# Transposing the routed activations with the DMA engines instead of TensorE, one tile later

## The edit

For tiles 8 to 29, g is no longer transposed by TensorE. ScalarE copies g into two planes of 16-bit halves (`part_g`) and issues a DMA transpose of the two planes from its own queue; one pass of its loop later it joins the transposed halves into a 32-bit gT in SBUF and casts that to gT_hi (`join_g`). VectorE makes gT_lo of tile t-1 after the routing of tile t, and finishes tile t-1 then. TensorE does the LoRA product of tile t-2 behind matmul 14 of tile t's projection, one tile later than before. At the end of the kernel the transposes and LoRA products of the last three tiles are placed anew among the base matmuls of the last tile. Tiles 0 to 7, 30 and 31 keep the transpose on TensorE.

```diff
+    BY_DMA = range(EARLY, TILES - 2)
...
             def hi_gT(t, ps):
-                act.wait_ge(gT_mm, t + 1)
+                act.wait_ge(gT_mm, t + 1 if t < EARLY else t + 1 - len(BY_DMA))
                 nc.scalar.copy(gT_hi[:, t % 2, :], ps).then_inc(gT_hi_done, 1)
+            def part_g(t):
+                p, n = t % 2, t - EARLY + 1
+                act.wait_ge(g_done, t + 1)
+                nc.scalar.copy(g_parts[:, p, :, :], g[:, p, :].bitcast(U16).rearrange("p (n h) -> p h n", h=2)).then_inc(parted, 1)
+                act.wait_ge(parted, n)
+                act.dma_start_transpose(gT_parts[:, p, :, :], g_parts[:, p, :, :].rearrange("p h n -> p (h n)")).then_inc(gT_in, 16)
+            def join_g(t):
+                p, n = t % 2, t - EARLY + 1
+                act.wait_ge(gT_in, 16 * n)
+                nc.scalar.copy(gT[:, p, :].bitcast(U16).rearrange("p (n h) -> p h n", h=2), gT_parts[:, p, :, :]).then_inc(joined, 1)
+                act.wait_ge(joined, n)
+                nc.scalar.copy(gT_hi[:, p, :], gT[:, p, :]).then_inc(gT_hi_done, 1)
...                                  # ScalarE's loop, behind hi_y(t + 2)
-                if t < LAST:
+                if t - 1 in BY_DMA:
+                    join_g(t - 1)
+                if t in BY_DMA:
+                    part_g(t)
+                elif t < LAST:
                     hi_gT(t, ps_gT(t))
...                                  # VectorE's loop, behind route(t) and lo_y(t + 2)
-                lo_gT(t, ps_gT(t))
+                if t not in BY_DMA:
+                    lo_gT(t, ps_gT(t))
+                if t - 1 in BY_DMA:
+                    lo_gT(t - 1, gT[:, (t - 1) % 2, :])
...
-                finish(t)
+                if t not in BY_DMA:
+                    finish(t)
+                if t - 1 in BY_DMA:
+                    finish(t - 1)
             route(LAST - 1, ps_out(LAST - 1)[:, :, BH:HALF], route_scratch(ps_out(LAST - 1)[:, 1, :], HALF))
+            lo_gT(LAST - 2, gT[:, (LAST - 2) % 2, :])
             route(LAST, ps_small_last, route_scratch(ps_y_all[:, LAST % 2, :], 384),
                   in_gap=lambda: lo_gT(LAST - 1, ps_gT(LAST - 1)))
+            finish(LAST - 2)
...                                  # TensorE's loop
-                project(t, 0, TRANSPOSE_AT)
-                transpose_g(t - 1, ps_gT(t - 1))
-                project(t, TRANSPOSE_AT, LORA_AT)
-                if t == 1:
-                    pe.wait_ge(lb_lo_done, 1)
-                lora_out(t - 1)
-                project(t, LORA_AT, 6 * C).then_inc(proj_mm, 1)
+                if t - 1 not in BY_DMA:
+                    ...              # as before
+                else:
+                    project(t, 0, LATE_LORA_AT)     # LATE_LORA_AT = 14
+                    if t - 2 in BY_DMA:
+                        lora_out(t - 2)
+                    project(t, LATE_LORA_AT, 6 * C).then_inc(proj_mm, 1)
...                                  # TensorE's end
-            base(0, 8)
+            base(0, 2)
             transpose_g(LAST - 1, ps_gT(LAST - 1))
-            base(8, 14)
+            base(2, 6)
+            lora_out(LAST - 2)
+            base(6, 9)
+            transpose_g(LAST, ps_gT_last, start=True)
             lora_out(LAST - 1)
-            transpose_g(LAST, ps_gT_last, start=True)
-            base(14, 6 * C)
+            base(9, 6 * C)
```

More of the change, by code:

```diff
@@ L7 @@
 F32R = mybir.dt.float32r
+U16 = mybir.dt.uint16
 ALU = mybir.AluOpType
@@ L33, in adaln_ffn_program @@
     LAST = TILES - 1
-    TRANSPOSE_AT, LORA_AT = 12, 20
+    TRANSPOSE_AT, LORA_AT, LATE_LORA_AT = 12, 20, 14
     BUFS = 3
+    BY_DMA = range(EARLY, TILES - 2)
     def out_buffer(t):
@@ L87, in adaln_ffn_program @@
         g = sb("g", [P, 2, ER])
+        g_parts = sb("g_parts", [P, 2, 2, ER], U16)
+        gT_parts = sb("gT_parts", [P, 2, 2, P], U16)
+        gT = sb("gT", [P, 2, P])
         gT_hi = sb("gT_hi", [P, 2, P], F32R)
@@ L149, in adaln_ffn_program @@
         proj_mm, g_done, gT_mm, gT_hi_done, gT_lo_done = (sem(n) for n in ("proj_mm", "g_done", "gT_mm", "gT_hi_done", "gT_lo_done"))
+        parted, gT_in, joined = sem("parted"), sem("gT_in"), sem("joined")
         z_done, zs_done, cs_done, tau_done, wgt_done = (sem(n) for n in ("z_done", "zs_done", "cs_done", "tau_done", "wgt_done"))
@@ L535, in _ @@
                     pe.wait_ge(out_done, last_in_buffer(t) + 1)
-                project(t, 0, TRANSPOSE_AT)
-                transpose_g(t - 1, ps_gT(t - 1))
-                project(t, TRANSPOSE_AT, LORA_AT)
-                if t == 1:
-                    pe.wait_ge(lb_lo_done, 1)
-                lora_out(t - 1)
-                project(t, LORA_AT, 6 * C).then_inc(proj_mm, 1)
+                if t - 1 not in BY_DMA:
+                    project(t, 0, TRANSPOSE_AT)
+                    transpose_g(t - 1, ps_gT(t - 1))
+                    project(t, TRANSPOSE_AT, LORA_AT)
+                    if t == 1:
+                        pe.wait_ge(lb_lo_done, 1)
+                    lora_out(t - 1)
+                    project(t, LORA_AT, 6 * C).then_inc(proj_mm, 1)
+                else:
[3 more added lines that the diff above has]
+                    project(t, LATE_LORA_AT, 6 * C).then_inc(proj_mm, 1)
                 if t + 2 == EARLY:
```

## What the kernel has to compute

```python
def cond(x, embedding):                       # a channel mix per sample
    h = gelu(gelu(embedding @ W0 + b0) @ W1 + b1)
    att = softmax(h @ W2 + b2)
    agg_w = einsum('bk,koi->boi', att, weight[..., 0])
    return einsum('boi,bih->boh', agg_w, x) + (att @ bias_k)[:, :, None]

def ffn(x):                                   # base projection + routed LoRA
    base_out = einsum('bsd,od->bso', x, W_base) + b_base
    weights = sparsemax(einsum('bsd,ed->bse', x, W_router) + b_router)
    h = einsum('bsd,edr->bser', x, lora_A)
    return base_out + einsum('bser,bse,ero->bso', h, weights, lora_B)

out = x + ffn(cond(x, cond_128))
```

## The kernel as it stood

| | before |
|---|---|
| median of 3 runs (lowest to highest) | 186.52 us (186.14 to 186.87) |
| the profiled execution's own time | 186.46 us |
| its span | 184.6 us |
| PE busy | 180.1 us (98%) |
| DVE busy | 107.8 us (58%) |
| ACT busy | 60.0 us (32%) |
| POOL busy | 95.1 us (52%) |
| granted TensorE clock | 1.0 of full speed |
| mean of one split of gT on DVE (L372) | 292 ns |
| mean of one cast of gT on ACT (L258) | 265 ns |

### Its profile

The page is one execution under the profiler, slowest core; times in us unless marked ns, Lnnn a source line. Parts: engine busy times, 40 slices in busy tenths (PEclk is TensorE's granted clock), DMA queues, the critical chain, the costliest instruction groups (busy, mean ns, idle before and its releaser), DMA issues.

```text
span 184.6 us, 3417 instructions
## 1 busy us (share of the span) xinstructions
PE 180.1 (98%) x1288; PEld 176.0 (95%) x1288; DVE 107.8 (58%) x386; ACT 60.0 (32%) x125; POOL 95.1 (52%) x81
## 2 busy tenths in 40 slices
PE   7999999999999999999999999999999999999993
PEld 6688999999999999999999999999999999999992
DVE  2587877765645546656454466554545665545473
ACT  3855455431331333213313332133233322322320
POOL 8595944445554434455544444555444455554453
PEclk9999999999999999999999999999999999999999
DMA  6989999311110111111001111110011111100113
GB/s 173 378 302 399 388 387 387 111 57 57 57 44 16 57 59 60 57 59 60 36 21 57 60 57 57 57 60 30 27 60 59 57 57 60 57 24 33 60 57 114
DMA packets 10543, 19.42 MB, mean 105 GB/s; under 512 B 1176, under 2 KB 1688, under 8 KB 10528
## 3 DMA queue, kind: packets, MB, share of 16 engines
q1 hardware_dynamic: 10528, 19.21, 28.3%
HBM read 10.82 MB, written 8.39 MB: 104 GB/s over the span
## 4 chain that ended last, share of the span: by engine, by line
PE 96%; POOL 1%; POOLq 1%; ACT 0%; issue 0%; DVE 0%; DVEq 0%
PE ps_o L499 58%; PE ps_y L484 15%; PE ps_o L510 11%; PE ps_o L446 3%; PE ps_o L505 2%; PE ps_o L440 1%; PE ps_o L472 1%; POOLq L45 1%; POOL xs L207 1%; PE ps_y L552 1%; PE ps_o L525 1%; PE ps_o L480 1%; PE ps_o L560 1%; PE ps_y L454 0%; PE ps_y L457 0%; ACT ab_row L253 0%
## 5 line engine op out<-in xcount | busy, mean ns | idle before, releaser
L207 POOL TENSOR_TENSOR xs<-xs,ab_row 128x512 f32<-128x512 f32 x32 | 41.2, 1288 | 77.4 <-ACT ab_row L253 77.4
L499 PE MATMUL ps_o<-proj_hi,y_hi 128*128 128x324 f32 x240 | 60.3, 333 | 0.0
L499 PE MATMUL ps_o<-proj_lo,y_hi 128*128 128x324 f32 x240 | 55.3, 312 | 0.0
L499 PE MATMUL ps_o<-proj_hi,y_lo 128*128 128x324 f32 x240 | 55.1, 310 | 0.0
L210 POOL TENSOR_TENSOR xs<-xs,b_base 128x512 f32<-128x512 f32 x32 | 41.0, 1282 | 4.6
L405 DVE TENSOR_TENSOR xs<-ps_o,xs 128x512 f32<-128x512 f32 x31 | 21.4, 691 | 36.9 <-PE ps_o L510 36.9
L244 ACT CAST y_hi<-ps_y 128x512 fp32r<-128x512 f32 x31 | 18.2, 586 | 70.2 <-PE ps_y L484 70.2
L499 PEld LDWEIGHTS ps_o<-proj_hi,y_lo 128*128 128x128 f32 x240 | 40.6, 188 | 0.0
L499 PEld LDWEIGHTS ps_o<-proj_lo,y_hi 128*128 128x128 f32 x240 | 39.4, 188 | 0.0
L499 PEld LDWEIGHTS ps_o<-proj_hi,y_hi 128*128 128x128 f32 x240 | 38.2, 189 | 0.2
L484 PE MATMUL ps_y<-mixm,xs 128*128 128x128 f32 x248 | 32.7, 275 | 0.0
(11 more groups left out here) (96 smaller groups left out, 152.7 us busy)
## 6 DMA issues: line engine op xcount, KB each, us to landing
xs<-x_in_dram SPq DMA_DIRECT2D x32, 256.0 KB, 8.9
out_dram<-xs SPq DMA_DIRECT2D x31, 256.0 KB, 2.0
proj_raw<-proj_dram SPq DMA_DIRECT2D x4, 388.0 KB, 4.1
lb_raw<-lora_b_dram SPq DMA_DIRECT2D x1, 256.0 KB, 5.5
b_base<-b_row_dram SPq DMA_DIRECT2D x1, 256.0 KB, 6.6
out_dram<-xs SPq DMA_DIRECT2D x2, 128.0 KB, 1.8
cond_sb<-cond_dram SPq DMA_DIRECT2D x1, 205.0 KB, 2.6
const_sb<-consts_dram SPq DMA_DIRECT2D x1, 68.0 KB, 3.2
```

The lines of the kernel that those rows point to most:

```text
L207: nc.gpsimd.tensor_tensor(xs[:, t, :], xs[:, t, :], ab_row[:, t % 2, :], ALU.add).then_inc(x_ab_done, 1)
L499: mm = nc.tensor.matmul(ps_out(t)[:, h, 0:HALF], a[:, t % 2, c, :], b[:, c, h, :], start=(m < 2), stop=(m >= 6 * C - 2), skip_group_check= ...
```

## Measured

The kernel now needs 1.0% less time.

The kernel takes 184.63 us (median of 4 runs, 184.37 to 185.28) against 186.47 us before (median of 4 runs): a ratio of 0.9897 with a 95% interval of 0.9874 to 0.9921, so it is faster by about 1.0%. The span of the profiled execution went from 184.6 to 182.9 us.

A forecast was written before the change was run, and what follows sets the result against it. The prediction took TensorE as the bound: -2.2 us for removed transposes, +0.6 us for loop waits and +0.6 us at the end gave -1.0 us, hence 185.5 us, range 184.2 to 194; faster 0.49, within 0.5% 0.21, slower 0.30.

The forecast's parts named there:

- What the change gains: On TensorE, tiles 8 to 29: removing 22 transposes at about 0.10 us each saves 2.2 us; LoRA products only move.
- A wait for gT_lo in the loop: Behind matmul 14, TensorE wants gT_lo about when VectorE finishes it; margin near zero, charged 0.03 us in 21 tiles, 0.6 us.
- The DMA transpose lands in time: In the loop, transposed halves have some 4 us to be issued and land, so no wait was expected.
- The chain that would have made the kernel slower: DMA transpose over 4 us to landing, or ScalarE's queue held for 0.5 us more per tile: about 197 us; slower 0.30.
- The end gives back 0.6 us: At the kernel's end, transposes of tiles 30 and 31 wait about 0.3 and 0.6 us, against some 0.2 us before: 0.6 us.

## Afterwards

### Why the prediction was right in direction and too small in size

**What the change gains: right.** The forecast took TensorE as the bound and a transpose as 0.10 us of its time, 2.2 us for 22. The tile period fell from 5.285 to 5.177 us, so it is 0.108 us for each of 22 tiles, or 2.4 us. That this is the main cause is shown from both sides: with the DMA path whole and 22 idle transposes put back on TensorE, the kernel took 187.13 us at a period of 5.287 us; with the LoRA product one tile later but the transposes on TensorE, it took 186.42 us at 5.286 us, no different from before. Only without those 22 instructions on TensorE did the period fall to 5.18 us and the time to 184.63 us.

**A wait for gT_lo in the loop: mis-sized, and the step that failed.** The forecast charged 0.03 us in 21 tiles, 0.6 us, as it saw VectorE and TensorE arrive together. They nearly do: gT_lo ends at 102.46 us and the weight load of the LoRA product starts at 102.58 us, and in 19 tiles of the loop the gap is 0.11 to 0.12 us. But the view of waits has no wait of TensorE in the loop, so the charge was 0.0 us. In a single run with the product two matmuls earlier, the kernel took 188.56 us: TensorE waited 0.21 us in each tile and the period rose to 5.377 us. A hand-over from VectorE to TensorE takes 0.06 us there, which leaves a margin of about 0.06 us in the changed kernel. So a margin near zero cost nothing until it was crossed, and then something in every tile. A small mean charge fits neither case; the doubt belonged in the range. ScalarE was as near to the edge as VectorE: its join of the transposed halves took 0.49 us, not the 0.35 us of the forecast, and its gT_hi ended at 102.14 us, 0.03 us before VectorE's split into gT_lo started.

**The DMA transpose lands in time: right.** The forecast gave it some 4 us. It held ScalarE's queue 1.19 us and landed 2.3 us after its issue (3.5 us at most), from 102.48 to about 104.8 us, 1.7 us ahead of the join at 106.49 us. The chain that would have made the kernel slower, over 4 us to landing, did not occur.

**The end gives back 0.6 us: the size near by luck, the reason half right.** The forecast's own terms, waits of 0.3 and 0.6 us against 0.2 us before, add up to 0.7 us and not 0.6. It gave back 0.7 us: from the routing of tile 30 to the last adds it is 1.39 us longer, of which 0.70 us is the LoRA product of tile 29 that only moved. The forecast named two waits, for the transposes of tiles 30 and 31, and both are there (0.3 and 0.4 us of weight-load wait). It missed a third, 0.4 us ahead of the LoRA product of tile 29, and why the routing of tile 31 starts late: VectorE's split of tile 29 into gT_lo took 1.10 us in place of 0.29 us, as a GpSimd add ran beside it. With that add held back until the split was done, the split took 0.28 us, TensorE's wait for it went, and the kernel took 183.94 us at a span of 182.0 us, 0.9 us less, 0.8 us of it behind the start of the routing of tile 30. That the end still came out near the forecast is luck: to its last matmul TensorE lost 1.1 us there beyond the moved product (5.65 us from the routing of tile 30 before, 7.44 us after), and 0.4 us of it was hidden. The kernel before had held its last adds back for a GpSimd add, a wait of 0.83 us of VectorE, and started them 0.44 us behind the start of its last matmul; the changed kernel starts them 0.04 us behind it.

**The sum.** By rows, -2.4 + 0.0 + 0.7 = -1.7 us, the difference of the spans (184.6 to 182.9), against -1.0 us forecast (-2.2 + 0.6 + 0.6). The measured 184.63 us lies 0.9 us below the forecast 185.5 us, and 0.6 us of it is the wait that never came; it lies 0.4 us above the lower end of the range that was given, 184.2 us.

### What to carry to other kernels

Where one engine works without a gap, the distance between starts around an instruction is what its removal is worth, and other engines may be given far more work for it as long as they end in time: here 18.6 us more on ScalarE bought 2.4 us on TensorE. A margin between two engines that is near zero is not to be charged as a small mean: it is nothing or a wait in every tile, and moving the consumer by one or two instructions tells which. When an operand moves from PSUM to SBUF, look at what GpSimd does at that moment, and at what else waits in the queue that issues the transfer.

### What the runs showed of the hardware

A VectorE subtraction whose two inputs both lie in SBUF was held up by a GpSimd add: 1.10 us beside it, 0.28 us with the add held back. In the changed kernel the 22 splits of this form have a median of 293 ns; the three that started while a GpSimd add ran took longer, and each ended about 0.15 us behind that add. The other 19 started 0.05 to 0.06 us after an add had ended, so the loop was spared by little. Tile 8's, in the timeline of the changed kernel:

```profile
64.90 1.30 POOL L218 TENSOR_TENSOR xs<-xs,b_base 128x512 f32<-128x512 f32 x1
...
65.88 0.47 DVE L399 TENSOR_TENSOR gT_lo<-gT,gT_hi 128x128 fp32r<-128x128 f32 x1
```

Tile 9's took 0.34 us (the add 70.03 to 71.32 us, the split 71.14 to 71.48 us) and tile 29's 1.10 us. The same subtraction with one input in PSUM took 0.28 us beside a running add, and the y_lo split with one input in PSUM (0.69 us, 101.46 to 102.15) is not longer for the add that ran beside it until 102.12.

The Trainium skill, page "Advanced Engine Details and Errata", section "GPSIMD Details", says that the Pool engine shares a read and a write interface with VectorE and conflicts with VectorE instructions that have two SBUF inputs. The trace agrees: 1.10 us beside the add, 0.28 us with the add held back.

A DMA transpose of 64 KB from SBUF to SBUF (288 packets each, 6336 in all for 22) held its issuing queue for 1.19 us and landed in 2.3 us (median; 3.5 us at most), hardly later than a 256 KB store in 2.0 us, though a store held its own queue for only 0.33 us. The granted TensorE clock stayed at full speed, 2.4 GHz (1.000 of it before, 0.999 after).
